# A group-norm and sparse 3x3 convolution with residual: double-buffered block copy of x, eviction split over ScalarE and VectorE

**Profiler page.** The page is one execution under the profiler, slowest core; times in us unless marked ns, Lnnn a source line. Parts: engine busy times, 40 slices in busy tenths (PEclk is TensorE's granted clock), DMA queues, the critical chain, the costliest instruction groups (busy, mean ns, idle before and its releaser), DMA issues.

```text
span 2017.2 us, 27523 instructions
## 1 busy us (share of the span) xinstructions
PE 1894.1 (94%) x9979; PEld 971.5 (48%) x9979; DVE 1833.6 (91%) x1772; ACT 1207.9 (60%) x1348; POOL 136.2 (7%) x247
## 2 busy tenths in 40 slices
PE   0599999999999999999999999999999999999998
PEld 0244544555445545444545454445544555455554
DVE  7999998999999999999999999899999999999992
ACT  4656666666666656656666665666656666664442
POOL 4000000000000000000000000000000000000000
PEclk9799999999999999999999999999999999999999
DMA  8466666666566666666665665656666566654431
GB/s 255 144 182 186 190 192 177 190 192 187 183 186 184 190 182 187 185 181 192 191 191 182 187 191 180 191 178 192 180 185 193 185 192 185 188 177 129 139 114 73
DMA packets 173030, 362.39 MB, mean 180 GB/s; under 512 B 72032, under 2 KB 144096, under 8 KB 172896
## 3 DMA queue, kind: packets, MB, share of 16 engines
q1 hardware_dynamic: 140640, 155.00, 31.8%
q0 software_dynamic: 32256, 205.54, 27.4%
HBM read 232.03 MB, written 128.45 MB: 179 GB/s over the span
## 4 chain that ended last, share of the span: by engine, by line
DVE 38%; DMA 21%; issue 17%; SPq 11%; ACT 8%; PE 4%; DVEq 0%; POOL 0%; POOLq 0%; ACTq 0%
DMA xb<-x 21%; DVE mask_b L583 11%; SPq L261 10%; ACT xb L385 8%; DVE tmp L567 6%; DVE tmp L568 5%; DVE tmp L578 3%; PE banks L744 3%; DVE tmp L572 3%; DVE x L598 2%; SPq L266 1%; DVE tmp L570 1%; DVE v L608 1%; DVE v L609 1%; DVE v L610 1%
## 5 line engine op out<-in xcount | busy, mean ns | idle before, releaser
L744 PE MATMUL banks<-x,w_hi 128*128 128x444 f16 (+3 forms) x4032 | 835.1, 352 | 0.0
L744 PE MATMUL banks<-v,w_sum 128*128 128x444 f16 (+1 forms) x2688 | 583.3, 353 | 21.7 <-DVE v L610 19.3
L744 PEld LDWEIGHTS banks<-x,w_hi 128*128 128x128 f16 x4032 | 395.7, 98 | 368.2 <-issue 3.7
L385 ACT ACTIVATE xb<-xb,params 128x1792 f32<-128x1792 f32 x110 | 196.8, 1789 | 510.7 <-DMA xb<-x 505.3
L744 PEld LDWEIGHTS banks<-v,w_sum 128*128 128x128 f16 x2688 | 263.0, 99 | 264.3 <-issue 25.4
L429 ACT ACTIVATE junk<-xs,shift 128x1792 f16<-128x1792 f32 x214 | 379.7, 1774 | 7.2 <-DMA xs<-x 6.6
L744 PE MATMUL banks<-v,w_lo 128*128 128x444 f16 (+1 forms) x1344 | 328.5, 353 | 44.5 <-ACT m L408 43.1
L393 ACT ACTIVATE x<-z,params 128x1792 f16<-128x1792 f32 x112 | 200.4, 1790 | 215.8 <-DVE z L592 215.8
L744 PE MATMUL banks<-v,w_hi 128*128 128x444 f16 (+1 forms) x1344 | 328.3, 353 | 0.0
L418 ACT ACTIVATE stage<-banks,bias_s,w_pow 128x896 f32<-128x896 f32 x224 | 241.8, 1080 | 34.6 <-PE banks L800 27.5
L615 DVE TENSOR_TENSOR xs<-xs,stage 128x1792 f32<-128x1792 f32 x112 | 226.1, 2019 | 23.4 <-ACT stage L418 23.4
(11 more groups left out here) (84 smaller groups left out, 1027.5 us busy)
## 6 DMA issues: line engine op xcount, KB each, us to landing
xs<-x POOLq DMA_DIRECT2D x112, 896.0 KB, 4.8
out<-xs POOLq DMA_DIRECT2D x112, 896.0 KB, 3.8
xb<-x SPq DMA_DIRECT2D x440, 224.0 KB, 4.0
mask_dram<-mask_b SPq DMA_DIRECT2D x112, 224.0 KB, 2.1
mask_c<-mask_dram SPq DMA_DIRECT2D x112, 224.0 KB, 4.2
stage<-x SPq DMA_DIRECT2D x4, 224.0 KB, 7.3
xs<-x SPq DMA_DIRECT2D x4, 224.0 KB, 7.8
v<-weight SPq DMA_DIRECT2D x1, 576.0 KB, 3.6
```

Of the source, the lines that this page charges most:

```text
L385: nc.scalar.activation(blk, blk, ACT.Abs, bias=params[:, p, 1:2], scale=1.0).then_inc(abs_done, 1)
L744: return nc.tensor.matmul(dst[:, :, u:v], w, src[:, :, u + dx:v + dx], start=start, stop=stop, skip_group_check=True)
```

**Timings so far.**

| what | before |
|---|---|
| time, median of 3 runs | 2023.66 us (2020.96 to 2027.30) |
| span of the profiled execution, first to last instruction | 2017.2 us |
| TensorE matmul, busy | 1894.1 us (94%), 9979 matmuls |
| VectorE, busy | 1833.6 us (91%) |
| ScalarE, busy | 1207.9 us (60%) |
| mean granted clock of TensorE | 0.993 |

**Task.**

```python
# x: (16, 128, 112, 112) f32, weight: (128, 128, 3, 3), bias: (128,)
def sparse4(t):                      # along the channels, in blocks of 4: keep the 2 largest |values|
    a = abs(t); thr = second_largest(a)
    return where((a >= thr) & (a != 0), t, 0)
v = group_norm(x, G=32, eps=1e-5)    # groups of 4 channels, statistics over 4 x 112 x 112
out = x + conv3x3(sparse4(v), sparse4(weight), padding=1) + bias
```

**Change tried.**

`stage` goes; `xb` gets two buffers, and chunks alternate between them, so that a load is issued two chunks ahead (after the mask of chunk c, chunk c + 2 is loaded). Ahead of the first matmul into an odd bank, ScalarE fills the bank with x and bias, scaled to the bank's units, and the matmuls accumulate onto it (an early matmul into each odd bank goes ahead of the first fill); later ScalarE writes the odd bank, scaled back, straight into the odd rows of `xs`. For the even rows ScalarE adds the bias to x in place, and VectorE evicts both even banks of a chunk in one operation that scales, adds x and writes `xs`. ScalarE's |x - mean| moves behind `high` in its order and to five chunks ahead. The cells for statistics move to the even banks.

```diff
-        xb = sb("xb", [P, BLOCK, QPIX], F32)
+        xb = sb("xb", [P, 2, BLOCK, QPIX], F32)
-        stage = sb("stage", [P, CROWS, W], F32)
...
             def slot(i, b, p, s, t):                     # SyncE
                 if exists(t + 4):
-                    fi, fp, fk = ahead(i, p, s, 5)
-                    move_mask(t + 4, (2 * fi + fp, fk) if exists(t + 5) else None)
+                    fi, fp, fk = ahead(i, p, s, 6)
+                    move_mask(t + 4, (2 * fi + fp, fk) if exists(t + 6) else None, xb_use(fi, fp, fk)[0])
...
-            def evacuate(t, p, s, q):                    # ScalarE
+            def evacuate_odd(t, p, s, q):
                 act.wait_ge(quad_done, QUADS * t + q + 1)
-                if q == 0:
-                    act.wait_ge(stage_free, t + 1)
-                dst = stage[:, q * QROWS:(q + 1) * QROWS, :].rearrange("p (r e) w -> p e r w", e=2)
-                src = banks[:, bank_set(p, s, q), :, 0:TPIX].rearrange("p e (r w) -> p e r w", w=W)
-                nc.scalar.activation(dst, src, ACT.Identity, bias=bias_s[:, 0:1],
-                                     scale=w_pow[:, 3:4]).then_inc(set_free, 1)
+                nc.scalar.activation(rows_of(p, s, 1)[:, q * QP:(q + 1) * QP, :], odd_bank(p, s, q), ACT.Copy,
+                                     scale=w_pow[:, 3:4]).then_inc(odd_done, 1)
+            def add_bias(t, i, p, s):
+                act.wait_ge(z_done, t + 1)
+                nc.scalar.activation(rows_of(p, s, 0), rows_of(p, s, 0), ACT.Identity, bias=bias_s[:, 0:1],
+                                     scale=1.0).then_inc(biased, 1)
+            def seed(t, p, s, q):
+                if isinstance(t, int) and t < 2:
+                    act.wait_ge(bits_set, 1)
+                else:
+                    act.wait_ge(odd_done, QUADS * t + q + 1 - SETS)
+                nc.scalar.activation(odd_bank(p, s, q), rows_of(p, s, 1)[:, q * QP:(q + 1) * QP, :], ACT.Identity,
+                                     bias=seed_bias[:, 0:1], scale=w_pow[:, 4:5]).then_inc(seeded, 1)
...
             absolute(2, 0, 0, 2)                         # ScalarE, ahead of the loop
+            for t in range(2):
+                for q in range(QUADS):
+                    seed(t, 0, t, q)
...
             high(2, 0, 0, 2)
+            absolute(4, 0, 0, 4)
+            add_bias(0, 0, 0, 0)
+            add_bias(1, 0, 0, 1)
...
                 keep_m1(t, p, s, 1)                      # ScalarE, a slot of the loop
-                if exists(t + 4):
-                    absolute(t + 4, *ahead(i, p, s, 4))
                 if exists(t + 12):
                     add_up(fi, fp, fk, False, before)
-                evacuate(t, p, s, 0)
+                evacuate_odd(t, p, s, 0)
+                if exists(t + 2):
+                    seed(t + 2, nq, nk, 0)
+                    add_bias(t + 2, ni, nq, nk)
                 keep_both(t, p, s, 1)
...
                     high(t + 3, *ahead(i, p, s, 3))
+                if exists(t + 5):
+                    absolute(t + 5, *ahead(i, p, s, 5))
                 if exists(t + 12):
                     add_up(fi, fp, fk, True, before + 1)
-                evacuate(t, p, s, 1)
+                evacuate_odd(t, p, s, 1)
+                if exists(t + 2):
+                    seed(t + 2, nq, nk, 1)
...
             def residual(t, k, p):                       # VectorE
-                dve.wait_ge(set_free, QUADS * (t + 1) + SETS)
-                V.tensor_tensor(xs[:, p, pix(k)], xs[:, p, pix(k)], stage[:, :, :].rearrange("p h w -> p (h w)"),
-                                ALU.add).then_inc(stage_free, 1)
+                dve.wait_ge(quad_done, QUADS * (t + 1))
+                dve.wait_ge(biased, t + 1)
+                rows_e = xs[:, p, pix(k)].rearrange("p (q r e w) -> p e q r w", q=QUADS, e=2, w=W)[:, 0, :, :, :]
+                first = bank_set(p, k, 0)
+                e_banks = banks[:, first:first + QUADS, 0, 0:TPIX].rearrange("p q (r w) -> p q r w", w=W)
+                V.scalar_tensor_tensor(out=rows_e, in0=e_banks, scalar=w_pow[:, 3:4], in1=rows_e,
+                                       op0=ALU.mult, op1=ALU.add).then_inc(even_done, 1)
...
             def first_step(t, p, s, q):                  # TensorE
-                pe.wait_ge(set_free, QUADS * t + q + 1)
+                pe.wait_ge(even_done, t + 1)
                 correction(p, s, q, 0, 1, half_sum(0, 1), half_sum(0, 0), start=True).then_inc(m1_done, 1)
-                main(p, s, q, 1, True)
+                pe.wait_ge(seeded, QUADS * t + q + 1)
+                main(p, s, q, 1, False)
```

More of the change, by code:

```diff
@@ L41 @@
 WSCALE = 4096.0
-TINY = 2.0 ** -100
+TINY = 2.0 ** -90
 MSCALE = 2.0 ** -13
@@ L95, in conv_kernel @@
         bias_s = sb("bias_s", [P, 1], F32)
-        w_pow = sb("w_pow", [P, 4], F32)
+        w_pow = sb("w_pow", [P, 5], F32)
+        seed_bias = sb("seed_bias", [P, 1], F32)
         shift = sb("shift", [P, 1], F32)
@@ L114, in stat_cell @@
         def stat_cell(b_set, n):
-            return banks[:, b_set, 1, TPIX + n:TPIX + n + 1]
+            return banks[:, b_set, 0, TPIX + n:TPIX + n + 1]
         weight_space = v16[:, :, :, :, :, :].rearrange("p r v n h w -> p (r v n h w)").bitcast(F32)
@@ L147, in conv_kernel @@
              w_sum[:, 1].rearrange("p m k o -> p (m k) o"), 0.5)]
-        first_blocks = [xb[:, :, :], stage[:, :, :].rearrange("p h w -> p (h w)").rearrange("p (j n) -> p j n", j=BLOCK),
-                        xs[:, 1, PIX - CPIX:PIX].rearrange("p (j n) -> p j n", j=BLOCK), xb[:, :, :]]
+        first_blocks = [xb[:, 0, :, :], xb[:, 1, :, :],
+                        xs[:, 1, PIX - CPIX:PIX].rearrange("p (j n) -> p j n", j=BLOCK), xb[:, 0, :, :],
+                        xb[:, 1, :, :]]
         consts_in = sem("consts_in")
@@ L156, in conv_kernel @@
         stored = [[sem(f"stored{p}{k}") for k in range(CHUNKS)] for p in range(2)]
-        xb_loaded = sem("xb_loaded")
-        early_loaded = [sem("early_loaded1"), sem("early_loaded2")]
+        xb_loaded = [sem("xb_loaded0"), sem("xb_loaded1")]
+        early_loaded = sem("early_loaded")
         zeroed = sem("zeroed")
@@ L207, in conv_kernel @@
         quad_done = sem("quad_done")
-        set_free = sem("set_free")
-        stage_free = sem("stage_free")
+        even_done = sem("even_done")
+        odd_done = sem("odd_done")
+        biased = sem("biased")
+        w_scales = sem("w_scales")
+        bits_set = sem("bits_set")
+        seeded = sem("seeded")
         mask_dram = nc.dram_tensor("mask_dram", (QUARTERS, P * QPIX), U8).ap()
@@ L248, in ahead, with xb_use @@
             return i + m // (2 * CHUNKS), m // CHUNKS % 2, m % CHUNKS
+        def xb_use(i, p, k):
+            m = CHUNKS * p + k
+            return (m + 1) % 2, CHUNKS * i + (m + 1) // 2
         def pix(k):
@@ L261, in load_block, with move_mask @@
                     sp.dma_start(dst[GROUPS * q:GROUPS * (q + 1), :, :], x_block[b, :, :, px]).then_inc(done, 16)
-            def move_mask(c, following):
+            def move_mask(c, following, buf=0):
                 sp.wait_ge(mask_done, c + 1)
@@ L267, in move_mask @@
                 if following is not None:
-                    load_block(*following, xb[:, :, :], xb_loaded)
+                    load_block(*following, xb[:, buf, :, :], xb_loaded[buf])
                 sp.wait_ge(mask_out_done, 16 * (c + 1))
@@ L283, in _ @@
             sp.wait_ge(x_loaded[0][CHUNKS - 3], 16)
[L284 to L288, removed]
+            load_block(0, 0, first_blocks[0], xb_loaded[0])
+            load_block(0, 1, first_blocks[1], xb_loaded[1])
+            load_block(0, 2, first_blocks[2], early_loaded)
+            move_mask(0, (0, 3), 0)
             sp.wait_ge(mask_moved, 16)
-            move_mask(1, None)
+            move_mask(1, (0, 4), 1)
             move_mask(2, None)
-            move_mask(3, (0, 4))
+            move_mask(3, (0, 5), 0)
             def slot(i, b, p, s, t):
                 if exists(t + 4):
-                    fi, fp, fk = ahead(i, p, s, 5)
-                    move_mask(t + 4, (2 * fi + fp, fk) if exists(t + 5) else None)
+                    fi, fp, fk = ahead(i, p, s, 6)
+                    move_mask(t + 4, (2 * fi + fp, fk) if exists(t + 6) else None, xb_use(fi, fp, fk)[0])
             slots(sp, slot)
@@ L345, in _ @@
             split_weights()
-            pool.wait_ge(early_loaded[1], 64)
+            pool.wait_ge(early_loaded, 64)
             second_image(0, 1)
@@ L358, in slot @@
             def slot(i, b, p, s, t):
-                pool.wait_ge(stage_free, t + 2)
+                pool.wait_ge(odd_done, QUADS * (t + 1))
+                pool.wait_ge(even_done, t + 3)
                 pool.dma_start(out_chan[b, :, pix(s)], xs[:, p, pix(s)]).then_inc(stored[p][s], 16)
@@ L373, in _, with absolute @@
         def _(act):
[L374 to L380, removed]
+            def absolute(c, i, p, k):
+                buf, uses = xb_use(i, p, k)
```

(100 more changed lines are left out.)

**Predicted.** It took the single block buffer's loop to hold TensorE just short of its own limit; 2023.7 - 41 (steady stretch) - 5 (rest) - 2 (last eviction) + 6 (start) gave about 1982 us, range 1967 to 2006.

**Effect.** The edit saved 2.7% of the run time.

| | before | after |
|---|---|---|
| time, median | 2025.5 us (4 runs, 2021.0 to 2028.0) | 1969.3 us (4 runs, 1967.5 to 1971.1) |
| span of the profiled execution | 2017.2 us | 1969.6 us (that run took 1971.1 us) |
| TensorE matmul busy | 94% | 95% |
| VectorE busy | 1833.6 us, 91% | 1734.9 us, 88% |
| ScalarE busy | 1207.9 us, 60% | 1389.6 us, 71% |

The ratio is 0.9726, with a 95% interval of 0.971 to 0.9743: 2.7% faster. The median of before is that of the runs made together with those of after.

What follows compares the result with a forecast made beforehand.

Steps and rivals of the forecast that it cites:

- the steady stretch: From 160 to 1560 us of the trace: some 7,180 matmuls gain 0.006 us each, about 41 us.
- the loop of the single buffer: Mask, load, ScalarE's absolute value, VectorE's compare: keeps TensorE at 0.195 us a matmul, against 0.189 us near the end.
- TensorE alone sets the pace afterwards: After the change, TensorE at 16.7 us a chunk is the limit, with VectorE about 15.2 and ScalarE near 12.
- VectorE shedding work: VectorE's residual goes from 2.02 to an estimated 1.1 us, taking VectorE from 16.1 to about 15.2 us a chunk.
- The fills and odd evictions: ScalarE gains two of each a chunk, about 0.54 us apiece, and loses two evictions of 1.08 us.
- The forecast way to slower: ScalarE's longer order delivers the intermediate's copy about 1 us late per chunk: 17.7 us period, about 2070 us; slower had 0.04.
- the slack of about 2 us: On ScalarE, spare time of about 2 us ahead of the copy of the intermediate that TensorE needs.
- The start: Fills and bias passes ahead of the loop delay the first chunk by about 6 us.
- The end: The shorter last eviction at the kernel's end gains 2 us.
- what was called the rest: Time outside the stretch from 160 to 1560 us, forecast to gain some 5 us.

**Why the prediction was right.**

The main cause: in the kernel before, a loop through one buffer held TensorE back. Mask written, next block load issued and landed, |x - mean| on ScalarE, comparison on VectorE with a product for another chunk in the middle of it, mask written: from 160 to 1560 us of the trace one such turn, one chunk, took 17.33 us on average. With the loop opened a chunk takes 16.82 us, the pace of TensorE. TensorE went from one matmul per 0.1949 us to one per 0.1886 us in the steady stretch, and the time from 2025.5 to 1969.3 us; 112 chunks times 0.51 us come to 57 us, which is all of it.

- The forecast that the loop of the single buffer keeps TensorE from its limit was right. With the change kept but the second buffer taken away and |x - mean| put back at its old place, the kernel took 2030.6 us, slightly more than before the change, at 17.42 us a chunk.
- The forecast that TensorE alone sets the pace afterwards was right. With 224 matmuls left out of the changed kernel (one of nine taps into the odd banks), it took 40.0 us less, and TensorE's share of the chain that ended last is 94% in the changed kernel. The Trainium skill, in the page "VectorE: DVE Perf Modes", section "The TRN2 errata", puts a matmul at 6 + N cycles of 2.4 GHz, which gives an estimate of 0.189 us for 448 columns; the trace's 0.1886 us, a mean over matmuls that are mostly of 444 and 448 columns, agrees.
- The prediction also counted on VectorE shedding work, so that it comes to lie below TensorE. The size was about right (1.1 us forecast for the residual, 1.15 us measured, from 2.02), but the work was not needed: with about 1 us a chunk handed back to VectorE, the changed kernel took 1970.7 us, the same. VectorE, busy for 16.1 us a chunk before the change, was already below the 16.8 us at which TensorE sets the pace; only its wait for the loop had put it above.
- The fills and odd evictions were mis-sized: 0.54 us each was forecast, from copies out of PSUM into f16, and they took 0.73 and 0.62 us. It did not matter, since ScalarE is at 71% and delivers its copies in time: TensorE waits some 7 us for them in the whole trace, where it had waited 81 us. ScalarE works in order, so before the change those copies stood behind |x - mean|, which was waiting for a load: in one turn |x - mean| began at 1009.23 us, after 4.69 us of waiting; the result that the copy takes was there by 1009.26, the copy began at 1013.67, behind |x - mean|, a sum and an eviction, and TensorE had stood idle for 1.02 us when it went on at 1014.25. The Trainium skill, page "PSUM — Partial Sum Buffer", section "Engine vs sequencer instructions", says the queues of ScalarE and VectorE are strictly first in, first out, and the trace agrees for ScalarE in this turn: the copy was not taken ahead of the three. The wait for the load did not hold TensorE back by itself, though, only the length of the turn did: with nothing but the product of x and mask moved out of the comparison, ScalarE still waited 325 us for loads, and TensorE only 9 us for copies.
- The forecast way to slower, the longer ScalarE order delivering the copies about 1 us late in every chunk, did not come about. In one chunk after the change the copy was done at 803.53 us and the matmuls that use it began at 805.66, which is the slack of about 2 us that was forecast.
- The time was 1969.3 us against 1982 forecast, 2.3 us above the lower end of the range, since three errors went the same way. The steady stretch from 160 to 1560 us gave 7181 times (0.1950 - 0.1888), 44 us, instead of 41 (7,180 times 0.006 us, as the forecast has it, is 43; unrounded rates give its 41). The start cost about 4 us instead of 6 (20 matmuls fewer done by 160 us). The end, forecast at 7 us with what was called the rest, gave 7 us by subtraction; its parts are not separated. Together they make the 47.6 us by which the span fell, where the forecast sum was 42. The other 8.6 us of the measured 56.2 lie in which executions were profiled; against them stands a base that was 2025.5 us rather than the 2023.7 of the forecast. In the timed runs that list both, the time is about 1.5 us more than the span, so the profiled execution of before, with a span of 2017.2 us, probably took about 2019 us, less than any of the 17 timed runs of that kernel (2021 to 2030 us). That is some 7 us below the median of 2025.5; the other 1.8 us are what the profiled run of after (1971.1 us) lies above its median. A saving read from a trace faster than its own median comes out too small. That last step is worked out and was not tested.

What the prediction did not see is that neither the second buffer nor the new eviction was needed. In the kernel before, VectorE did the product of x with the mask between two steps of the comparison, inside the loop, after having idled for 1.2 us until the loop came back. With that product alone moved ahead of the comparison, one buffer and the old eviction, the kernel took 1968.2 us, ratio 0.9713 (0.9697 to 0.9729), beside 0.9726 (0.971 to 0.9743) of the whole change, and a chunk took 16.78 us. What the rest of the change adds is only slack: TensorE has 50% of the chain that ended last with the product moved, and 94% with the whole change.

**What to carry to other kernels.**

When one engine idles for a loop through a buffer, first write down one turn of it from the chain of waits, and look for work on that engine that lies inside the turn and doesn't belong to it: moving it into the idle time can shorten the turn and costs no memory. The Trainium skill, page "Trainium Kernel Development and Optimization", section "Best Practices", advises double-buffering to overlap DMA with compute; here it did work, and took 56 us off, but moving one instruction of VectorE ahead of four others took 57 us off. In this kernel, work taken off an engine that waits for the loop turned into more waiting: with one buffer, 97 us less work in the residual gave 100 us more waiting and no time.

**What the runs showed of the hardware.**

A fill of PSUM out of SBUF by ScalarE (128x448, f32) took 0.729 us, a copy from PSUM to SBUF 0.624 us into f32 rows with a gap between them and 0.52 to 0.54 us into packed f16. Two sizes of f32 from SBUF to SBUF, 896 elements in 1.027 us and 1792 in 1.777 us (a bias pass over rows with a gap and an absolute value over packed ones), give by a straight line an estimate of 0.65 us for 448, so writing into PSUM was not the cheaper direction here, as far as such an estimate goes. The Trainium skill, page "ScalarE: Activation LUTs", section "Step-by-step: what each stage is for", calls a write from ScalarE into PSUM faster than one into SBUF; with SBUF as the source of both, these rows and the estimate don't show that.

VectorE's scale-and-add of 896 f32 elements with one operand in PSUM, across two banks, took 1.146 us; a minimum of two operands of that size, both in SBUF, took 1.087 us. The operations differ, so the 0.06 us between them can't be put down to PSUM alone.
